# RWKV time mixing in a two-layer kernel: where the next block's k, w, a and r projections stand, and what the first block waits for

## The edit

The next block's k0, k1, w1, a1, r0 and r1 are each put behind one half-level of the inversion (`s_t(0)`, `s_w(1)`, `s_t(1)`, ...), z0 behind `s_u`, z1 and the two aa around `s_y`, all ahead of the product with `W_o`; ACT's list is changed to match. The PSUM slot of each projection is taken from a table, `PLACE`, with its own waits. v1 and rt0 change places, and vt0 and vt1 come behind `spread`. The weights have six semaphores in place of one, and are loaded in a slightly different order; the scan's `carry` and the `sel` matrix are built before the masks and have semaphores of their own, so that ACT, the scan and `spread` no longer wait for the masks, which are waited for ahead of the first use.

```diff
 MIXES = "kwargv"
-PROJ = ("k0", "k1", "w1", "a1", "r0", "r1", "z0", "z1", "aa0", "aa1", "g1", "ns0", "v0", "v1", "rt0",
+PROJ = ("k0", "k1", "w1", "a1", "r0", "r1", "z0", "z1", "aa0", "aa1", "g1", "ns0", "v0", "rt0", "v1",
         "vt0", "vt1", "gg0", "gg1")
+PLACE = ((0, 1), (1, 1), (0, 0), (1, 0), (0, 1), (1, 1), (0, 2), (0, 3), (0, 0), (0, 1), (1, 0), (1, 1), (0, 2), (0, 0), (0, 3),
+         (0, 1), (1, 0), (1, 1), (0, 2))
 NQ = len(PROJ)
-RING = 6
...
-        ring = [bank[0][:, 2, :], bank[0][:, 3, :], bank[0][:, 0, :], bank[0][:, 1, :], bank[1][:, 0, :], bank[1][:, 1, :]]
+        place = [bank[u][:, i, :] for u, i in PLACE]
         late = [bank[1][:, 2, :], bank[1][:, 3, :]]
         prm_loaded = sc.sem("prm_loaded")
-        loaded = sc.sem("loaded")
+        loaded = {n: sc.sem(f"loaded_{n}") for n in ("k", "low", "r", "v", "gate", "out")}
+        sel_ready = sc.sem("sel_ready")
...
-                for dst, src in ((W["Wk"][:, :, :], w["W_k"].rearrange("(h p) n -> p h n", p=P)),
-                                 (w1[:, :, :], w["w1"].rearrange("(h p) n -> p h n", p=P)),
-                                 (a1[:, :, :], w["a1"].rearrange("(h p) n -> p h n", p=P)),
-                                 (W["Wr"][:, :, :], w["W_r"].rearrange("(h p) n -> p h n", p=P)),
-                                 (w2[:, :], w["w2"]), (a2[:, :], w["a2"]),
-                                 (W["Wv"][:, :, :], w["W_v"].rearrange("(h p) n -> p h n", p=P)),
-                                 (g1[:, :, :], w["g1"].rearrange("(h p) n -> p h n", p=P)), (g2[:, :], w["g2"]),
-                                 (W["Wo"][:, :, :], w["W_o"].rearrange("(h p) n -> p h n", p=P))):
-                    sp.dma_start(dst, src).then_inc(loaded, 16)
-            LOADED = 10 * 16
+                for n, dst, src in (("k", W["Wk"][:, :, :], w["W_k"].rearrange("(h p) n -> p h n", p=P)),
+                                    ("low", w1[:, :, :], w["w1"].rearrange("(h p) n -> p h n", p=P)),
+                                    ("low", a1[:, :, :], w["a1"].rearrange("(h p) n -> p h n", p=P)),
+                                    ("low", w2[:, :], w["w2"]), ("low", a2[:, :], w["a2"]),
+                                    ("r", W["Wr"][:, :, :], w["W_r"].rearrange("(h p) n -> p h n", p=P)),
+                                    ("gate", g1[:, :, :], w["g1"].rearrange("(h p) n -> p h n", p=P)), ("gate", g2[:, :], w["g2"]),
+                                    ("v", W["Wv"][:, :, :], w["W_v"].rearrange("(h p) n -> p h n", p=P)),
+                                    ("out", W["Wo"][:, :, :], w["W_o"].rearrange("(h p) n -> p h n", p=P))):
+                    sp.dma_start(dst, src).then_inc(loaded[n], 16)
...
+                ch.link(pool.memset(carry[:, :], 1.0))
+                cv = carry[:, :].rearrange("p (a b) -> p a b", b=SQ)
+                ch.link(pool.memset(cv[:, :, 0:1], 0.0))
+                pool.sem_inc(carry_ready, 1)
+                ch.link(pool.memset(sel[:, :, :], 1.0))
+                ch.link(pool.affine_select(out=sel[:, :, :], in_=sel[:, :, :], compare_op=ALU.is_ge, fill=0.0, base=0,
+                                           pattern=[[-1, 16], [0, RN]], channel_multiplier=1))
+                ch.link(pool.affine_select(out=sel[:, :, :], in_=sel[:, :, :], compare_op=ALU.is_ge, fill=0.0, base=0,
+                                           pattern=[[1, 16], [0, RN]], channel_multiplier=-1))
+                pool.sem_inc(sel_ready, 1)
...
+                EARLIER = {i: max(j for j in range(i) if PLACE[j] == PLACE[i]) for i in range(NQ) if PLACE[i] in PLACE[:i]}
...
-                    dst = ring[i % RING]
+                    dst = place[i]
...
-                    if i >= RING:
-                        pe.wait_ge(proj_out, first + i - RING + 1)
-                    elif i >= 2 and b:
-                        pe.wait_ge(y_out[0 if i < 4 else 1], b)
+                    if i in EARLIER:
+                        pe.wait_ge(proj_out, first + EARLIER[i] + 1)
+                    if b:
+                        if q == "k0":
+                            pe.wait_ge(xv_out[0], b)
+                        if q == "k1":
+                            pe.wait_ge(xv_out[1], b)
+                        if q == "w1":
+                            pe.wait_ge(g_out[0], b * 2)
+                        if q == "a1":
+                            pe.wait_ge(g_out[1], b * 2)
+                        if q == "z0":
+                            pe.wait_ge(w_out[0], b * (NL + 1))
+                        if q == "z1":
+                            pe.wait_ge(t_out[0], b * NL)
+                        if q in ("aa0", "aa1"):
+                            pe.wait_ge(y_out[0], b)
+                        if q in ("g1", "ns0"):
+                            pe.wait_ge(y_out[1], b)
                     if q in ("w1", "a1", "g1"):
+                        pe.wait_ge(loaded["gate"], 32) if q == "g1" else pe.wait_ge(loaded["low"], 64)
...
+                        pe.wait_ge(loaded[q[0]], 16)
...
-                    pe.wait_ge(masks_ready, 1)
+                    pe.wait_ge(sel_ready, 1)
...
-                pe.wait_ge(loaded, LOADED)
-                project(0, "k0")
-                project(0, "k1")
-                project(0, "w1")
-                project(0, "a1")
+                for q in ("k0", "k1", "w1", "a1", "r0", "r1", "z0", "z1", "aa0", "aa1"):
+                    project(0, q)
                 for b in range(NBLK):
-                    for q in ("r0", "r1", "z0", "z1", "aa0", "aa1", "g1", "ns0", "v0", "v1", "rt0", "vt0", "vt1"):
+                    for q in ("g1", "ns0", "v0", "rt0", "v1"):
                         project(b, q)
                     spread(b)
+                    project(b, "vt0")
+                    project(b, "vt1")
                     project(b, "gg0")
                     project(b, "gg1")
                     bonuses(b)
...
+                    more = b + 1 < NBLK
                     halves([s_t(0)])
-                    for l in range(1, NL):
-                        halves([s_w(l), s_t(l)])
+                    if more:
+                        project(b + 1, "k0")
+                    halves([s_w(1)])
+                    if more:
+                        project(b + 1, "k1")
+                    halves([s_t(1)])
+                    if more:
+                        project(b + 1, "w1")
+                    halves([s_w(2)])
+                    if more:
+                        project(b + 1, "a1")
+                    halves([s_t(2)])
+                    if more:
+                        project(b + 1, "r0")
+                    halves([s_w(3)])
+                    if more:
+                        project(b + 1, "r1")
+                    halves([s_t(3)])
+                    if more:
+                        pe.wait_ge(proj_out, (b + 1) * NQ + PROJ.index("a1") + 1)
                     halves([s_u])
-                    if b + 1 < NBLK:
-                        project(b + 1, "k0")
-                    halves([s_y])
-                    if b + 1 < NBLK:
-                        project(b + 1, "k1")
-                        project(b + 1, "w1")
-                        project(b + 1, "a1")
+                    if more:
+                        project(b + 1, "z0")
+                        pe.wait_ge(proj_out, (b + 1) * NQ + PROJ.index("r1") + 1)
+                    s_y(0)
+                    if more:
+                        project(b + 1, "z1")
+                    s_y(1)
+                    if more:
+                        project(b + 1, "aa0")
+                        project(b + 1, "aa1")
+                    pe.wait_ge(loaded["out"], 16)
...
-                act.wait_ge(masks_ready, 1)
...
-                for q in ("k0", "k1", "w1", "a1"):
+                for q in ("k0", "k1", "w1", "a1", "r0", "r1", "z0", "z1", "aa0", "aa1"):
                     projected(0, q)
                 for b in range(NBLK):
-                    for q in ("r0", "r1", "z0", "z1", "aa0", "aa1", "g1", "ns0", "v0", "v1", "rt0"):
+                    for q in ("g1", "ns0", "v0", "rt0", "v1"):
...
+                    more = b + 1 < NBLK
+                    if b == 0:
+                        act.wait_ge(masks_ready, 1)
                     pad_inv(0)(0)
                     pad_ak(0)
                     s_w(0)(0)
                     s_xv(0)
                     s_w(0)(1)
                     s_xv(1)
-                    for l in range(1, NL):
-                        halves([pad_inv(l), s_w(l)])
-                        if l == 1:
-                            pad_outputs(0)
-                        if l == 2:
-                            pad_outputs(1)
+                    halves([pad_inv(1)])
+                    if more:
+                        projected(b + 1, "k0")
+                    halves([s_w(1)])
+                    if more:
+                        projected(b + 1, "k1")
+                    halves([pad_inv(2)])
+                    if more:
```

(25 more changed lines are left out.)

## The program it belongs to

```python
def rwkv7_op(r, w, k, v, a, b):          # S0 = 0; T = 32 steps, 64 sequences, 4 heads of 64
    decay = exp(-exp(w))
    def step(S, inp):
        sa = einsum('bhij,bhj->bhi', S, at)
        S = S * wt[:, :, None, :] + sa[:, :, :, None] * bt[:, :, None, :] + vt[:, :, :, None] * kt[:, :, None, :]
        return S, einsum('bhij,bhj->bhi', S, rt)
xx = shift(x) - x
xr, xw, xk, xv, xa, xg = (x + xx * x_n for each of r, w, k, v, a, g)
r, k, v = xr @ W_r, xk @ W_k, xv @ W_v
w = -softplus(-(w0 + tanh(xw @ w1) @ w2)) - 0.5
a = sigmoid(a0 + xa @ a1 @ a2)
g = sigmoid(xg @ g1) @ g2
kk = normalised per head (k * k_k);  k2 = k * (1 + (a - 1) * k_a)
o = rwkv7_op(r, w, k2, v, -kk, kk * a) * gn_scale + gn_offset
o = o + sum(r * k2 * r_k) * v
out = (o * g) @ W_o
```

## The kernel as it stood

| | before |
|---|---|
| median of 3 runs | 2674.0 us |
| the profiled execution: its time, its span | 2672.99 us, 2671.2 us |
| PE, PE weight loads, DVE, ACT, POOL: busy share of the span | 83%, 69%, 57%, 42%, 28% |
| mean granted TensorE clock | 0.908 of full |
| the RWKV stage in the trace | about 1072 to 1406 us |
| start of the four blocks' scans on DVE: first, second, last | 1114.56, 1193.96, 1343.98 us |

### Its profile

The page is one execution under the profiler, slowest core; times in us unless marked ns, Lnnn a source line. Parts: engine busy times, 40 slices in busy tenths (PEclk is TensorE's granted clock), DMA queues, the critical chain, the costliest instruction groups (busy, mean ns, idle before and its releaser), DMA issues. The chain is left out here.

```text
span 2671.2 us, 61853 instructions
## 1 busy us (share of the span) xinstructions
PE 2229.5 (83%) x23706; PEld 1836.8 (69%) x23706; DVE 1534.4 (57%) x3219; ACT 1116.9 (42%) x2476; POOL 736.7 (28%) x713
## 2 busy tenths in 40 slices
PE   3899999999999997599982859954999997874795
PEld 2788888888888886277761637733999997462573
DVE  4677667676777765366657613354655656357533
ACT  1556556556665654344441113321444443242131
POOL 1122222222222221411111743322333332321542
PEclk7999999999999999777786879976999998996897
DMA  4100000000000000000007423342222221006234
GB/s 149 29 21 17 17 18 21 21 17 17 21 17 21 17 17 2 24 2 2 2 2 263 128 87 102 102 147 68 68 66 66 66 66 28 19 3 202 80 98 140
DMA packets 100339, 150.28 MB, mean 56 GB/s; under 512 B 16187, under 2 KB 68329, under 8 KB 97771
## 3 DMA queue, kind: packets, MB, share of 16 engines
q1 hardware_dynamic: 88746, 122.09, 16.0%
q0 software_dynamic: 10752, 25.25, 2.7%
q10 hardware_dynamic: 704, 1.05, 0.2%
HBM read 103.01 MB, written 49.47 MB: 57 GB/s over the span
## 5 line engine op out<-in xcount | busy, mean ns | idle before, releaser
L395 POOL TENSOR_TENSOR xm_cxl<-xm_cx,xm_cxh 128x512 fp32r<-128x512 f32 x64 | 81.8, 1279 | 656.3 <-ACT xm_cxh L567 656.3
L429 PE MATMUL xm_KA<-xa_wkvh,xm_cxh 128*128 128x512 f32 x512 | 211.8, 414 | 17.4 <-POOL xm_cxl L395 16.3
L628 ACT ACTIVATE xm_pr<-xm_sm,xm_neg 128x257 f32<-128x257 f32 x256 | 128.9, 505 | 217.0 <-DVE xm_neg L725 217.0
L429 PE MATMUL xm_KA<-xa_wkvl,xm_cxh 128*128 128x512 f32 x512 | 202.6, 396 | 0.0
L429 PE MATMUL xm_KA<-xa_wkvh,xm_cxl 128*128 128x512 f32 x512 | 202.6, 396 | 0.0
L2737 POOL TENSOR_TENSOR lm_cxl<-lm_cx,lm_cxh 128x512 fp32r<-128x512 f32 x64 | 82.6, 1291 | 254.8 <-DVE lm_cxh L2955 254.8
L764 DVE TENSOR_TENSOR xm_oT<-xm_S,xa_bv 128x512 f32<-128x512 f32 x64 | 44.3, 692 | 153.6 <-PE xm_S L539 153.6
L539 PE MATMUL xm_S<-xm_pT,xm_V 128*128 128x128 f32 x1024 | 128.8, 280 | 0.0
L390 POOL TENSOR_TENSOR xm_krs<-xm_kss,main_neg_half 128x8 f32<-128x8 f32 x64 | 104.8, 1637 | 79.6 <-DVE xm_kss L669 79.6
L429 PEld LDWEIGHTS xm_KA<-xa_wkvh,xm_cxh 128*128 128x128 f32 x512 | 96.9, 189 | 40.6 <-POOL xm_cxl L395 16.5
L539 PEld LDWEIGHTS xm_S<-xm_pT,xm_V 128*128 128x128 f32 x1024 | 120.8, 194 | 5.4 <-issue 5.2
(11 more groups left out here) (495 smaller groups left out, 6358.5 us busy)
## 6 DMA issues: line engine op xcount, KB each, us to landing
dram_f_rows<-r_blank SPq DMA_DIRECT2D x16, 1028.0 KB, 8.9
q_xg<-dram_f_rows SPq DMA_DIRECT2D x128, 128.5 KB, 2.2
xm_cx<-in_ctxT SPq DMA_DIRECT2D x64, 256.0 KB, 2.7
lm_cx<-in_ctxT SPq DMA_DIRECT2D x64, 256.0 KB, 3.1
lm_v<-dram_la_v_last SPq DMA_DIRECT2D x64, 136.0 KB, 3.3
r_w<-in_f_W SPq DMA_DIRECT2D x6, 1408.0 KB
q_back<-dram_f_outs SPq DMA_DIRECT2D x16, 512.0 KB, 4.5
q_back<-dram_f_outs SPq DMA_DIRECT2D x16, 256.0 KB, 3.9
```

The source lines that it names most:

```text
L395: pool.tensor_tensor(cxl[k][:, :, :], cx[k][:, :, :], cxh[k].bitcast(F32)[:, :, :], ALU.subtract).then_inc(cx_cut, 1)
L429: mm = pe.matmul(out, a, b, start=(i == 0), stop=(i == len(flat) - 1))
L628: act.activation(pr[:, j, :], sm[:, j, :], ACT.Exp, bias=neg[:, j:j + 1], accum_out=tot[:, j:j + 1]).then_inc(exp_out, 1)
```

## Timing with the edit

The kernel now needs 1.4% less time.

| | before | after |
|---|---|---|
| median | 2674.11 us (4 runs, 2673.35 to 2684.63) | 2638.61 us (4 runs, 2633.72 to 2642.77) |
| ratio | | 0.9858, 95% interval 0.9826 to 0.9889 |
| span of the profiled execution | 2671.2 us | 2640.0 us |
| first block, first DVE operation to first masked product | 63.4 us | 39.5 us |
| boundaries, y output to the next block's first masked product | 36.1, 36.1, 36.1 us | 25.5, 25.5, 25.5 us |

The kernel is about 35 us faster. The last three rows are worked out from DVE's timeline (the masked product is `mrb`, the first product of a block that DVE multiplies by a mask; the y output is the first `yT<-rwkv_bank`; the levels' stretch thus holds the four levels, `s_u` and the start of `s_y`).

A forecast was written before the change was run, and what follows sets the result against it. PE was taken to bound the RWKV stage almost everywhere, except a wait at the first block's start. 22 us there plus about 20 net in three blocks made 42 us: 2632 us, 8 times in 10 between 2617 and 2654.

The forecast's parts named there:

- The start: First block's start: ACT idle until 1106.06 us for GpSimd's masks; removing the wait books 22 us, all on the path.
- The step there: First block's start: PE starts near 1077.5 us, as soon as mix_k is written, and the scan begins near 1093.
- The fear that the masks' building would eat part of it: First block's start: contention of the masks with DVE eats part of the gain; counted within the 2682 us case.
- The boundaries: Three block boundaries: r, z and aa done before, scan starts once DVE added the output; 8 to 11 us each.
- The levels: Levels: 11 us of projections added, less 2 for k0, up to 10 us a block from clock; growth 2 or 3.
- the prediction's way to the other side: Levels' clock stays 0.50, projections cost twice, each block loses 10 us, masks contend: 2682 us (slower by over 0.2%: 0.04).

## Looking back

### Why the prediction was right in its sum, and where two of its terms were off

**The main cause of the outcome is the earlier start.** With the waits of the first block changed alone, and every projection left in its old place, the kernel took 2652.75 us, 21.9 us less; with the projections moved alone, and the old waits put back, it took 2665.04 us, 9.6 us less by the medians and 10 to 24 by the interval of the ratio. By the traces the RWKV stage, from its first DVE operation to its last y output, was 22.2 us shorter with the first, 12.8 with the second and 32.8 with both. The whole change took 2638.6 us where 2632 was forecast, inside the range of 2617 to 2654, and gained 35.5 us where 42 were booked.

**The start, booked at 22 us: right.** ACT had sat until 1106 us behind GpSimd's masks. It now starts at 1083, and the first masked product comes 23.9 us sooner, counted from the stage's first DVE operation. The step there was a little off: PE began at 1079.5 and not at 1077.5, because DVE began the first mix 1.1 us later than before and wrote it in 2.40 in place of 1.53 us, and the scan began at 1095.3 and not at 1093. The fear that the masks' building would eat part of it came true to the 0.77 us that DVE waited for them, and perhaps in that slower mix, with GpSimd at work beside it.

**The boundaries, booked at 8 to 11 us each: right.** A boundary is the stretch from a block's y output to the next block's first masked product. It went from 36.1 to 25.5 us, all three times. By PE's rows of before, k1 takes 1.9 us start to start, w1 and a1 3.6, r 3.5 and z0 about 1: together 10 us of PE work that left the boundary. It wasn't hidden, it was moved.

**The levels, booked to grow by 2 or 3 us: the term that was mis-sized.** This is the rest of a block, from its first masked product to its y output. The prediction set 11 us of added products, less 2 for k0, against up to 10 us from a higher clock, so that the clock would give back 6 or 7. With z0, which also landed there and wasn't counted, the added work is about 10 us. The three blocks grew by 8.2, 4.6 and 4.7 us, 17.6 in all where the 2 or 3 booked make 6 to 9; in two more traces with the moved projections it was 18.5 and 15.8 in all. So the clock gave back about 4 us a block, between 1 and 8. The mechanism is there in part. The mean clock of the three stretches rose from 0.61, 0.69 and 0.69 to 0.75, 0.88 and 0.84. Once at full it stayed there to the end of the levels (from about 1143, 1207 and 1274 us on), where before the second and third block ran at 0.50 throughout 1232 to 1244 and 1308 to 1320 us. But the dense products didn't bring it up at once. Each block still came into its levels at 0.50, after PE had stood mostly idle while DVE made the masked products, and in the first one both of the next block's k projections ran at half clock, 3.78 us each, as the prediction's way to the other side had it for all six; the clock turned at about 1141 us, 27 us behind the first masked product. With the old waits put back and the projections moved, it turned in the first block at about 1148 us, ahead of the first added product (1150.3 us), and that block grew by only 2.3 us.

**The last block wasn't in the sum.** Its instructions are those of before, and it became 5.4 us longer (32.2 to 37.5 us), since its levels ran at a mean clock of 0.59 and not 0.79. Every trace with the moved projections and nothing added in the last block has it so (37.5, 37.5 and 37.9 us), both traces without them have it at 32.2. That the move brings it about is likely by this, through the time at which the clock turns; how was not tried. Six useless dense products put into this block raised its clock from 0.59 to 0.84 and made it 4.6 us longer for 12.6 us of PE time. But before the change this block had reached full clock by itself, among sparse products alone, from about 1376 to 1386 us.

**So the moves as such gain little.** The 31.9 us from the boundaries went back into the levels: 17.6 in three blocks and 5.4 in the last, which leaves 8.9. That PE's shown busy time over these stretches fell by 8.2 us for the same instructions, and its idle time by only 0.7, says that these 8.9 us aren't gaps filled but products that ran at a higher clock, in the boundaries too (0.95 to 1.00). This is argued from the traces; no run held the clock fixed. On the clock the Trainium skill, "TensorE: Matmul & The Clock Gate", section "HAM oscillation — how this bites in real kernels", says that it falls where a kernel leaves PE idle too long between bursts of matmuls. The trace agrees for the fall at the start of each block's levels (PE busy 1.05 of 3.00 us at a clock of 0.66 in the first). Other falls in the traces came without such a gap: in the last block of before it went from 1.00 to 0.52 at about 1386 us with PE shown busy for 3.57 of the 4.00 us ahead. And in the last block after the change sparse products kept PE shown busy throughout from 1331 to 1358 us, and the clock stayed at 0.50; with the useless dense ones between them it was back at 1.00 within 17 us of the block's first masked product.

### What to carry to other kernels

Ask of work that is moved on a busy engine what else its new place changes: here PE had few gaps to fill, and 32 us saved at three boundaries shrank to 9, nearly all of it from the clock. Look at the parts that weren't touched as well: the last block, with the same instructions, gave back 5.4 us. Waits at a stage's start that stand for more than they need (one semaphore for ten weights, one for all masks) are cheap to split, and were worth about two thirds of this change. Where sparse products run at half clock with PE shown busy throughout, dense work between them can cost less than its own time: 4.6 us for 12.6 in one block, 2.3 to 9.1 for about 10 in the others. Price it with a useless product before moving a real one, and against the clock that the block has now.

### What the runs showed of the hardware that wasn't expected

GpSimd's masks, the same operations in another order, were finished 41 us after their first in the kernel after and 34 us in the kernel before. An operation on 128x32 that took 0.36 us alone took 1.17 to 1.39 us while DVE worked beside it on two inputs in SBUF, and DVE's first mix took 2.40 us, in place of 1.53, when GpSimd worked on `sel` beside it. The Trainium skill, "SBUF — State Buffer", section "SBUF: two separate sides", calls the port pair that the two share "an exclusive lock, not a bandwidth split"; the stretched operations agree. Work that is freed from waiting for GpSimd thus slows GpSimd, and the masks, which had been ready 32 us ahead of the first product that uses them, now held DVE up by 0.77 us.

The clock of one kernel's levels isn't the same from block to block nor from run to run: 0.75, 0.84, 0.88 and 0.92 were seen for the same instructions, with 41.9 to 47.9 us. The sum over the four blocks moved far less: 171.1, 172.5 and 173.4 us in three traces. Single runs scatter by 9 to 13 us with the moved projections and by 22 us in the kernel before, more than the 5.6 us that the useless products cost in one block, so their price was read from the block's own stretch. What the scatter comes from stays open; behind the stage, where nothing was changed, the traces differ by up to 5 us (1274.7 to 1280.0 us from the last y output to the end).
